# Graph layers with RMS norm: spreading the inverse roots by ones times a diagonal that GpSimd builds

**Trace summary.** The page is one execution under the profiler, slowest core; times in us unless marked ns, Lnnn a source line. Parts: engine busy times, 40 slices in busy tenths (PEclk is TensorE's granted clock), DMA queues, the critical chain, the costliest instruction groups (busy, mean ns, idle before and its releaser), DMA issues.

```text
span 2360.9 us, 32372 instructions
## 1 busy us (share of the span) xinstructions
PE 2276.1 (96%) x11094; PEld 1918.6 (81%) x11094; DVE 1909.3 (81%) x2906; ACT 1610.5 (68%) x2624; POOL 1097.2 (46%) x814
## 2 busy tenths in 40 slices
PE   1799999999999999999999999999999999999997
PEld 1688888888888888888888888877888888888886
DVE  4677878877778777788687787667999999999998
ACT  5567557657746756756756854467888888888884
POOL 1242423433334334243243243346767667676764
PEclk8899999999999999999999999999999999999999
DMA  9669868868957966965975971111222212121222
GB/s 202 147 153 219 187 146 206 202 144 187 229 126 184 231 141 161 233 163 141 238 168 135 231 167 43 61 65 45 73 62 63 72 55 81 54 81 54 75 60 54
DMA packets 170661, 315.19 MB, mean 134 GB/s; under 512 B 30464, under 2 KB 81152, under 8 KB 163328
## 3 DMA queue, kind: packets, MB, share of 16 engines
q1 hardware_dynamic: 165888, 296.34, 53.0%
q10 hardware_dynamic: 4608, 16.78, 1.9%
HBM read 262.68 MB, written 50.33 MB: 133 GB/s over the span
## 4 chain that ended last, share of the span: by engine, by line
PE 91%; DVE 2%; DMA 2%; ACT 2%; POOL 1%; SPq 1%; issue 1%; POOLq 0%; DVEq 0%; ACTq 0%
PE bank L1070 38%; PE bank L1080 19%; PE bank L1524 9%; PE bank L1505 5%; PE bank L1526 5%; PE bank L1507 5%; PE bank L1506 5%; PE bank L1039 3%; PE bank L1045 1%; PE bank L1487 1%; PE bank L1477 1%; DMA sum_rows<-adj 1%; SPq L401 1%; DMA x_rows<-adj 1%; POOL sum_sq L1305 1%
## 5 line engine op out<-in xcount | busy, mean ns | idle before, releaser
L1070 PE MATMUL bank<-unit_hi,feat 128*128 128x512 f32 x4096 | 1021.5, 392 | 21.0 <-ACT unit_hi L575 16.5
L1070 PEld LDWEIGHTS bank<-unit_hi,feat 128*128 128x128 f32 x4096 | 769.8, 189 | 181.4 <-ACT unit_hi L575 17.5
L575 ACT CAST unit_hi<-at 128x1024 fp32r<-128x1024 f32 x512 | 535.1, 1048 | 393.0 <-PE bank L1080 392.1
L817 DVE TENSOR_TENSOR unit_lo<-at,unit_hi 128x1024 fp32r<-128x1024 f32 x368 | 483.1, 1322 | 231.3 <-ACT unit_hi L575 229.7
L715 POOL TENSOR_TENSOR unit_lo<-at,unit_hi 128x1024 fp32r<-128x1024 f32 x144 | 356.1, 2473 | 671.0 <-ACT unit_hi L575 671.0
L1080 PE MATMUL bank<-unit_lo,feat 128*128 128x512 f32 x2048 | 549.3, 390 | 0.4 <-POOL unit_lo L715 0.4
L1080 PEld LDWEIGHTS bank<-unit_lo,feat 128*128 128x128 f32 x2048 | 385.9, 188 | 81.5 <-POOL unit_lo L715 0.8
L1524 PE MATMUL bank<-w2s,s_hi 128*128 128x512 f32 x960 | 340.1, 398 | 0.0
L1305 POOL TENSOR_TENSOR sum_sq<-sum_sq,sq 128x512 f32<-128x512 f32 x224 | 295.1, 1317 | 75.9 <-ACT sq L1257 32.3
L1526 PE MATMUL bank<-w2s,s_lo 128*128 128x256 f32 x960 | 269.5, 281 | 0.0
L1268 ACT ACTIVATE hid<-bank,b_sb 128x512 f32<-128x512 f32 x256 | 176.1, 688 | 82.6 <-PE bank L1507 81.2
(11 more groups left out here) (103 smaller groups left out, 2704.9 us busy)
## 6 DMA issues: line engine op xcount, KB each, us to landing
sum_rows<-adj SPq DMA_DIRECT2D x404, 256.0 KB, 5.1
x_rows<-adj SPq DMA_DIRECT2D x152, 256.0 KB, 7.3
third<-adj SPq DMA_DIRECT2D x148, 256.0 KB, 6.5
feat_x<-x SPq DMA_DIRECT2D x256, 64.0 KB, 4.5
third<-x SPq DMA_DIRECT2D x512, 32.0 KB, 3.5
x_scratch<-x SPq DMA_DIRECT2D x32, 512.0 KB, 6.3
agg_scratch<-agg_rows ACTq DMA_DIRECT2D x32, 512.0 KB, 6.7
agg_raw<-agg_scratch SPq DMA_DIRECT2D x32, 512.0 KB, 3.7
```

What stands on the lines that cost most here:

```text
L575: act.copy(ring_view(unit_hi, b, c, u), at_unit(b, c, u)).then_inc(hi_ready, 1)
L817: dve.tensor_tensor(ring_view(unit_lo, b, c, u), at_unit(b, c, u), ring_view(unit_hi, b, c, u).bitcast(F32), ALU.subtract).then_inc(dve_lo, 1)
L1070: pe.matmul(outs[ob], feat[:, t, part_of, ob * P:(ob + 1) * P], hi[:, tt, :], start=(t == 0 and part_of == 0), stop=False)
```

**Timings so far.**

| What | Value |
|---|---|
| Time, median of 3 runs | 2361.85 us (2361.62 to 2362.75) |
| Profiled execution: its own time | 2362.82 us |
| Its span in the profile | 2360.9 us |
| PE busy | 2276.1 us, 96% |
| DVE busy | 1909.3 us, 81% |
| ACT busy | 1610.5 us, 68% |
| Pool busy | 1097.2 us, 46% |
| PE's share of the chain that ended last | 91% |
| From 2000 to 2300 us: PE, DVE, ACT, Pool busy | 300.0, 286.0, 254.5, 209.7 us |
| PE clock granted, 2000 to 2300 us; 1580 to 1620 us | 1.00; 0.91 |
| Pool's 128x512 add (L1305), mean of one | 1317 ns |
| Start of a full-speed 128x512 pass of PE to the next | 0.23 us |

**Task.**

```python
# x (8, 2048, 256), adj (8, 2048, 2048), all float32
d = (adj.sum(-1) + 1e-05) ** -0.5
x = layernorm(x + (d[..., :, None] * adj * d[..., None, :]) @ (x @ W0) + bias)
agg = epsilon * x + adj @ x
h = agg @ W1 + b1                                  # 256 -> 1024
h = h * rsqrt(mean(h * h, -1) + 1e-06) * rms_weight
h = silu(h)
x = layernorm(x + h @ W2 + b2)                     # 1024 -> 256
```

**Change tried.** Before, PE spread the roots with four float32 products of one repeated column of `rms_inv` with the identity, 128 columns each. Now Pool rounds the roots into a high part (`rms_hi`) and keeps the rest (`rms_lo`), multiplies each with the identity into a diagonal of 128 columns per tile (`diag`, 128x512 for each part), and PE multiplies a matrix of ones with the two parts, 512 columns each. The spread moves from behind block 5 to behind block 7; in step 2 it moves behind the second block of the product with W2, and the sums of squares there from block 3 to block 6. In step 1 the last two blocks of chunk 0 are activated and split later. Memory for the diagonals and the ones is taken from buffers of the first stage, so Pool and PE enter the dense stage a little later.

```diff
-        w0s = sb("w0s", [P, DK, 2, D], F32R)
-        fold = sb("fold", [P, P])
+        w0s = keep("w0s", [P, DK, 2, D], F32R)
+        diag = nc.alloc_sbuf_tensor_at("diag", [P, 2, TPC, P], F32R, offset=w0_offset)
+        fold = keep("fold", [P, P])
+        ones_all = nc.alloc_sbuf_tensor_at("ones_all", [P, P], F32R, offset=fold_offset)
...
 # aggregation, Pool and PE: where the dense stage begins
                         if is_last and (c, u) == (CPB - 1, 3):
                             wait_lo(pool, b, LU + (NJ - 1) * UPC + 4)
+                            pool.wait_ge(y_ready, B * NT)
                             next(rest)
...
-                        if is_last and c == CPB - 1 and u in (0, 2, 3):
+                        if is_last and c == CPB - 1 and u in (0, 2, 4):
...
 # ScalarE, dense stage
+                    if i == 1 and h == 1:
+                        activate(0, 0, HK - 2)
+                        activate(0, 0, HK - 1)
...
-        for h in range(2, HK):
+        for h in range(2, HK - 2):
             activate(0, 0, h)
...
 # Pool, dense stage
+        def invert(m, o):
+            n = NJ * m + o + 1
+            pool.wait_ge(mean_ready, n)
+            pool.tensor_tensor(rms_inv[:, :], mean_sq[:, :], minus_half4[:, :], ALU.pow).then_inc(rms_ready, 1)
+            pool.wait_ge(rms_ready, n)
+            wait(pool, r_spread, n - 1)
+            pool.tensor_copy(rms_hi[:, :], rms_inv[:, :]).then_inc(rms_hi_ready, 1)
+            pool.wait_ge(rms_hi_ready, n)
+            pool.tensor_tensor(rms_lo[:, :], rms_inv[:, :], rms_hi[:, :].bitcast(F32), ALU.subtract)\
+                .then_inc(rms_lo_ready, 1)
+            unit = ident[:, :].unsqueeze(1).to_broadcast([P, TPC, P])
+            pool.tensor_tensor(diag[:, 0, :, :], unit, rms_hi[:, :].bitcast(F32).unsqueeze(2).to_broadcast([P, TPC, P]),
+                               ALU.mult).then_inc(diag_ready, 1)
+            pool.wait_ge(rms_lo_ready, n)
+            pool.tensor_tensor(diag[:, 1, :, :], unit, rms_lo[:, :].unsqueeze(2).to_broadcast([P, TPC, P]),
+                               ALU.mult).then_inc(diag_ready, 1)
...
         def step(m, o):
             i = NJ * m + o
             if there(m, o, 1) and i > 1:
-                pool.wait_ge(mean_ready, i)
-                pool.tensor_tensor(rms_inv[:, :], mean_sq[:, :], minus_half4[:, :], ALU.pow).then_inc(rms_ready, 1)
+                invert(m, o - 1)
             if there(m, o, 0):
                 for h in (1, 2):
                     add_square(m, o, h)
...
 # VectorE, dense stage
             if i == 1:
+                for h in (HK - 2, HK - 1):
+                    split(0, 0, h)
                 split_w2(0)
...
 # PE, dense stage
         def spread_rms(m, o):
             i = NJ * m + o
-            pe.wait_ge(rms_ready, i + 1)
             wait(pe, z_ready, i * HK)
-            for t in range(TPC):
-                last = pe.matmul(r_ps[:, t * P:(t + 1) * P], rms_inv[:, t:t + 1].to_broadcast([P, P]), ident[:, :],
-                                 start=True, stop=True)
+            for half in range(2):
+                pe.wait_ge(diag_ready, 2 * i + half + 1)
+                last = pe.matmul(r_ps[:, :], ones_all[:, :], diag[:, half, :, :].rearrange("p t n -> p (t n)"),
+                                 start=(half == 0), stop=(half == 1))
             last.then_inc(r_spread, 1)
...
-                    if i > 1 and h == (3 if i == 2 else 1):
+                    if i > 1 and h == (6 if i == 2 else 1):
                         sum_squares(m, o - 1)
-                    if i > 1 and h == (7 if i == 2 else 5):
+                    if i > 2 and h == 7:
                         spread_rms(m, o - 1)
...
+                    if i == 2 and h == 1:
+                        spread_rms(m, o - 1)
```

More of the change, by code:

```diff
@@ L97, in build @@
         w1_raw = nc.alloc_sbuf_tensor_at("w1_raw", [P, DK, H], F32, offset=sum_offset)
+        w0_offset = nc.sbuf_base
+        w0s = keep("w0s", [P, DK, 2, D], F32R)
+        diag = nc.alloc_sbuf_tensor_at("diag", [P, 2, TPC, P], F32R, offset=w0_offset)
+        fold_offset = nc.sbuf_base
+        fold = keep("fold", [P, P])
+        ones_all = nc.alloc_sbuf_tensor_at("ones_all", [P, P], F32R, offset=fold_offset)
         third_offset = nc.sbuf_base
@@ L157, in aggregate @@
         g[k] for k in ("adj_rows", "adj_nodes", "x_rows", "x_pairs", "agg_scratch", "x1_scratch"))
-    ident, psum, at, w1s, w2s, x1, x1_rows, sum_rows, agg_raw, agg, agg_rows, third = (
-        g[k] for k in ("ident", "psum", "at", "w1s", "w2s", "x1", "x1_rows", "sum_rows", "agg_raw", "agg", "agg_rows", "third"))
+    ident, psum, at, w1s, w2s, x1, x1_rows, sum_rows, agg_raw, agg, agg_rows, third, w0s, fold = (
+        g[k] for k in ("ident", "psum", "at", "w1s", "w2s", "x1", "x1_rows", "sum_rows", "agg_raw", "agg", "agg_rows", "third",
+                          "w0s", "fold"))
     b1_sb, rms_sb, agg_stored, agg_here, w_ready, w1_raw, w2_raw, w_in, w_hi = (
@@ L1106, in dense @@
                        "agg_stored", "agg_here", "w_ready", "w_in", "w_hi"))
+    diag, ones_all = g["diag"], g["ones_all"]
     NC = B * NJ
@@ L1121, in dense @@
     mean_sq = in_at("mean_sq", [P, TPC], 7.625 + 0 / 64)
+    rms_hi = in_at("rms_hi", [P, TPC], 7.75 + 4 / 64, F32R)
+    rms_lo = in_at("rms_lo", [P, TPC], 7.75 + 5 / 64)
     rms_inv = in_at("rms_inv", [P, TPC], 7.625 + 1 / 64)
@@ L1146, in dense @@
     rms_ready = sem("rms_ready")
+    rms_hi_ready = sem("rms_hi_ready")
+    rms_lo_ready = sem("rms_lo_ready")
+    diag_ready = sem("diag_ready")
     r_spread = sem("r_spread")
@@ L1296, in gpsimd_part @@
         pool.memset(ones[:, :], 1.0).then_inc(ones_set, 1)
+        pool.memset(ones_all[:, :].bitcast(F32), 1.0).then_inc(ones_set, 1)
         pool.memset(minus_half4[:, :], -0.5).then_inc(ones_set, 1)
         pool.memset(ln_eps4[:, :], LN_EPS).then_inc(ones_set, 1)
-        pool.wait_ge(ones_set, 3)
+        pool.wait_ge(ones_set, 4)
+        def invert(m, o):
[14 more added lines that the diff above has]
+                               ALU.mult).then_inc(diag_ready, 1)
         def add_square(m, o, h):
@@ L1333, in gpsimd_part @@
         step(0, 0)
-        pool.wait_ge(mean_ready, 1)
-        pool.tensor_tensor(rms_inv[:, :], mean_sq[:, :], minus_half4[:, :], ALU.pow).then_inc(rms_ready, 1)
+        invert(0, 0)
         yield
@@ L1464, in vector_part @@
             split(0, 0, h - 4)
-        for h in range(HK - 4, HK):
+        for h in (HK - 4, HK - 3):
             split(0, 0, h)
@@ L1583, in tensor_part @@
         yield
-        pe.wait_ge(ones_set, 3)
+        pe.wait_ge(ones_set, 4)
         sum_squares(0, 0)
```

**After the run.** The changed kernel takes 2409.91 us (median of four runs, 2408.04 to 2411.59) against 2362.3 us (2361.62 to 2363.5): a ratio of 1.02, with a 95% interval of 1.0187 to 1.0213. It is slower by about 48 us. The time lies inside the range, but the growth is half of the 98 us that were forecast.

A forecast was written before the change was run, and what follows sets the result against it. The prediction took the ring through Pool and rstd to bound the dense stage: 4.0 us more a step, 112 us over 28 steps, less some 10 us gained at the start, gives about 2460 us, range 2395 to 2500.

The forecast's parts named there:

- PE's own saving: Dense stage, spread on PE: 0.46 us instead of 0.81, so 0.35 to 0.43 us a step, some 11 us over 29 steps.
- The ring through Pool and rstd: Dense stage, from scaled output via mean of squares and Pool's rstd back: 24.1 us, as PE's step, with 1.10 us slack.
- The four Pool operations: On Pool ahead of the sums: two small, 1.0 to 1.2 us each, two 128x512, about 1.4 each; some 5.1 with waits.
- The later place of the spread: Dense stage, spread two blocks later on PE: costs 2.4 us by itself, but hidden behind the Pool chain.
- The reordered start: Steps 1 and 2, later sums and spread: may save 5 to 10 us of PE's idle time there.
- a step of 28 us: Dense stage: each step grows by 4.0 us to about 28 us, 112 us over 28 steps.

**Why the prediction was right in direction and wrong in size.**

**Main cause.** The change moves the spread from behind PE's block 5 to behind block 7, and puts four operations on Pool into its path to the last norm's rstd. Each of the two closes a ring, a chain of waits through several engines that leads back to its own start one step later; each ring is about 25.2 to 25.3 us long, where a step took 24.1 us. The old spread moved behind block 7 alone gave 2393.8 us (steps of 25.17 us, DVE waiting 2.73 us for the spread); the new spread put back behind block 5 still took 2403.5 us (25.29 us, DVE waiting 1.25 us for rstd). With both rings opened, the spread behind block 5 and rstd made ahead of the square sums, it took 2374.9 us, and steps of 24.45 us: 10 us over the kernel before instead of 48. Over 28 steps, 25.30 instead of 24.13 us are 33 of the 48.7 us between the profiled spans; dips of PE's clock in 8 steps, which lie on the ring of the spread, add about 9 us, the later start 6, and the end 1.

- *PE's own saving is small and does not set the time: right.* The spread holds PE for 0.46 us instead of 0.81, but the step is not PE's any more; PE waits about 1.1 us for ACT in most steps.
- *The ring through Pool and rstd has 1.1 us of slack, and Pool's new operations overrun it: right as a mechanism.* With the new spread put back behind block 5, the scaled output waited for rstd in 18 of 28 steps and began just when it was ready in the others.
- *The four Pool operations take 5.1 us, so a step grows by 4.0 us: wrong, the term that was mis-sized.* From the end of the power to the first sum were 2.49 us: the two small operations took 0.19 and 0.20 us, and the two of 128x512 1.04 each. Less the 1.1 us of slack, that is 1.4 us a step and not 4.0. The 1.18 us row of a 128x4 add, from which the small ones were priced, was no cost of the instruction. It ran beside a subtraction on DVE (1.54 us, 2039.79 to 2041.33 us) and ended 0.06 us after it. Once the Pool list had shifted, the same add took 0.20 us in 21 of 28 steps of the changed kernel. The second of Pool's two sums then ran beside the subtraction, and the pair took 3.53 instead of 2.73 us. With the new spread put back behind block 5, where this ring sets the step, it gained 1.37 us between power and sums and 0.79 in the sums, and lost 0.99 in the small add: 1.17 us. The Trainium skill, in "SBUF — State Buffer", section "Who interferes with whom", says that a DVE instruction with two SBUF inputs contends with a GpSimd instruction that reads SBUF; the trace agrees with it, by 0.20 and 1.18 us for the same 128x4 add.
- *The later place of the spread costs 2.4 us by itself but is hidden behind Pool's chain: wrong.* It would have been hidden behind a step of 28 us. At 25.3 us the two rings are equally long. Moved alone, in the kernel before, it lengthened the step by 1.04 us and cost 32 us in all.
- *The reordered start saves some 10 us: wrong.* The steady steps begin 5.9 us later. With the order of steps 1 and 2 put back they began at the same time, and between their first and third mean the new order was about 2 us shorter. The first mean itself comes 3.9 us later than before the change (1566.15 against 1562.22 us); in the three other profiles with the new order it came at 1563.4 to 1564.8. Pool and PE enter the dense stage later, but neither this part nor the other 2 us was isolated.
- *Not foreseen: PE's clock.* In 8 of 28 steps it fell to 1.2 GHz (a granted clock of 0.51) after the wait for ACT, and the passes on the ring came 0.43 instead of 0.23 us apart. With the new spread put back behind block 5 it fell in 12 steps, but they grew by 0.2 us each and not by 1.05.

What stays open is why the clock falls behind some waits and not behind others of the same length, and how the last 10 us of the run with both rings open divide between the late start (mean number 2 at 1629.39 us against 1624.80) and the DVE operations that run beside Pool's sums; both were read from traces, and neither was isolated.

**What to carry to other kernels.**

When a tuned pipeline has several rings of nearly the same length, undoing one part of a change shows its cost only if the other parts are undone as well: here opening the ring of the spread alone gave back 6 us of the 48, opening the ring through rstd alone cost 16 us more, and opening both gave back 37. Price a small operation on Pool by its shortest row, and look at what DVE does beside the long ones. Move a result that another engine waits for later only after adding up the whole way from its consumer back to its producer.

**What the runs showed of the hardware.**

- A 128x4 add on Pool took 0.20 us alone and 1.09 to 1.19 us beside a DVE subtraction with two SBUF inputs. It ended 0.06 to 0.07 us after the subtraction in the two steps shown, as if it had waited for that end. A 128x512 add there took 1.29 and 2.09 us. The other way, DVE's 128x512 subtraction took 1.18 to 1.32 us beside Pool's 128x512 adds, and 0.68 us otherwise, also beside Pool's adding of the bias.
- A 128x4 power took 1.02 us on Pool wherever it stood, five times a subtraction of that size.
- The diagonal, a 128x512 product of two broadcast operands on Pool, took 1.04 us, less than the plain 128x512 sum at 1.29 us.
- PE's waits behind one-column matmuls were followed by a clock of 1.2 GHz in some steps and not in others: in 7 of 19 steps where the wait was 1.05 to 1.12 us (the changed kernel), in 18 of 23 where it was 1.18 to 1.29 us (rstd ahead of the square sums), and in 11 of 14 where it was 1.44 to 1.50 us (the new spread behind block 5). With 0.53 us (the old spread behind block 7), and with 0.64 to 0.69 us (both rings opened), none was.
